# An early-fusion transformer layer: values' copies split around the turned probabilities, text statistics ahead of the patch variances, last pair turned in the scores' banks

## The edit

`v_copy` is called in two halves of two copies: the first where all four stood, the second in the next pass behind the first part of `pt_copy`. The text's eight `bn_stats`, their aggregates and the two operations behind them stand ahead of the four variances on VectorE, the power and offset that use them ahead of the masks on GpSimd, and the text's normalization ahead of two weight casts on ScalarE. The last pair is turned into banks 4 and 5, the scores' banks, so it waits for the last mask instead of the last copies of values; the outputs of the pair before go to bank 0 instead of 4.

```diff
-TEXT_EARLY = 2
-B_LAST = {NI - 3: 3, NI - 2: 4, NI - 1: 5}
+B_LAST = {NI - 3: 3, NI - 2: 0, NI - 1: 5}
 def turned_at(i):
-    return B_QA if i == NI - 1 else B_PT
+    return B_S + 2 if i == NI - 1 else B_PT
...
 # GpSimd: after the folds, ahead of the masks (moved up from behind rstd_t)
+            pool.wait_ge(lnv_ready, 1)
+            gp.tensor_tensor(rstd[:, TT:T], var1[:, TT:T], mhalf[:, 0:T - TT], ALU.pow).then_inc(text_scaled, 1)
+            pool.wait_ge(text_scaled, 1)
+            pool.wait_ge(text_mean, 1)
+            gp.tensor_tensor(text_off[:, TT:T], less_mean[:, TT:T], rstd[:, TT:T], ALU.mult).then_inc(text_scaled, 1)
             pool.wait_ge(temp_in, 16)
...
 # ScalarE: moved up from behind the two casts
+            act.wait_ge(text_scaled, 2)
+            for t in range(TT, T):
+                a.activation(hn[:, t], h[:, t], ACT.Identity, bias=text_off[:, t:t + 1], scale=rstd[:, t:t + 1]).then_inc(text_ready, 1)
             act.wait_ge(w1_in, 16)
             a.copy(w1b[:, :, :], w1i[:, :, :]).then_inc(w_cast, 1)
...
-            def v_copy(i):
+            def v_copy(i, halves=(0, 1)):
...
-                for m in range(2):
+                for m in halves:
...
                 if exists(i - 3):
-                    pt_copy(i - 3, 1)
+                    pt_copy(i - 3, 1, (0,))
+                if exists(i - 2):
+                    v_copy(i - 2, (1,))
+                if exists(i - 3):
+                    pt_copy(i - 3, 1, (1,))
...
                 if exists(i + 2):
-                    v_copy(i)
+                    v_copy(i, (0,))
...
 # VectorE
-            for t in range(TT, TT + TEXT_EARLY):
-                v.bn_stats(stats[:, t, :], h[:, t])
-            for t in range(TT):
-                variance(t)
-            for t in range(TT + TEXT_EARLY, T):
+            for t in range(TT, T):
                 ins = v.bn_stats(stats[:, t, :], h[:, t])
             then(ins)
-            dve.wait_ge(sq_summed, TT)
-            v.tensor_scalar(var_t[:, :], var_t[:, :], 1.0 / PATCH_DIM, EPS, ALU.mult, ALU.add).then_inc(var_ready, 1)
             for t in range(TT, T):
                 ins = v.bn_aggr(mv[:, t, :], stats[:, t, :])
             then(ins)
+            v.tensor_scalar(var1[:, TT:T], mv[:, TT:T, 1], EPS, None, ALU.add).then_inc(lnv_ready, 1)
             v.tensor_scalar(less_mean[:, TT:T], mv[:, TT:T, 0], -1.0, None, ALU.mult).then_inc(text_mean, 1)
-            v.tensor_scalar(var1[:, TT:T], mv[:, TT:T, 1], EPS, None, ALU.add).then_inc(lnv_ready, 1)
+            for t in range(TT):
+                variance(t)
+            dve.wait_ge(sq_summed, TT)
+            v.tensor_scalar(var_t[:, :], var_t[:, :], 1.0 / PATCH_DIM, EPS, ALU.mult, ALU.add).then_inc(var_ready, 1)
...
 # TensorE
+                if t == TT - 1:
+                    pe.wait_ge(sq_summed, TT)
...
                 if i == NI - 1:
-                    pe.wait_ge(v_ready, 2 * NI)
+                    pe.wait_ge(masked, NI)
```

More of the change, by code:

```diff
@@ L592, in _ @@
             gp.tensor_tensor(rstd_t[:, :], var_t[:, :], mhalf[:, 0:TT], ALU.pow).then_inc(rstd_ready, 1)
[L593 to L597, removed]
             for n, tiles in enumerate(TOGETHER):
@@ L704, in _ @@
             a.copy(w2b[:, :, :], w2i[:, :, :]).then_inc(w_cast, 1)
-            act.wait_ge(text_scaled, 2)
-            for t in range(TT, T):
-                a.activation(hn[:, t], h[:, t], ACT.Identity, bias=text_off[:, t:t + 1], scale=rstd[:, t:t + 1]).then_inc(text_ready, 1)
             for n in range(T):
@@ L1106, in _ @@
                 count = pairs.stop - pairs.start
-                v.tensor_copy(pt_end[:, pairs], ps[:, B_QA + 1 - n, 0:count * P].rearrange("p (j m k) -> p j m k", j=count, m=2)[:, :, :, 0:NTOK]).then_inc(pt_last, 1)
+                v.tensor_copy(pt_end[:, pairs], ps[:, turned_at(NI - 1) + 1 - n, 0:count * P].rearrange("p (j m k) -> p j m k", j=count, m=2)[:, :, :, 0:NTOK]).then_inc(pt_last, 1)
             dve.wait_ge(o_ps, NI)
```

## The program it belongs to

```python
h = tok(x)                                   # layernorm(tokens) @ W + b, 16 tokens per image
h = concatenate([h, txt], axis=1)            # 48 tokens of 192
# attention, 12 heads of 16
q, k, v = split(layernorm(h) @ w_qkv)
attn = q @ k.T * SCALE * (1 - temperature * eye)
h = h + softmax(attn) @ v @ w_proj + b_proj
# feed-forward with integer weights and a lookup table
q = clip(round(layernorm(h) / 0.02), -128, 127)
g = lut[clip(round((q @ W1.T + b1) * M1) - 10, -128, 127) + 128]
return h + ((g + 120) @ W2.T) * 1e-4 + b2
```

## Where the time went without the edit

| what | before |
|---|---|
| time, median of 3 (lowest, highest) | 141.61 us (141.6, 141.79) |
| the profiled execution: time, span | 141.73 us, 139.9 us |
| busy: PE, DVE, ACT, POOL | 125.4, 104.8, 84.6, 81.7 us |
| chain that ended last, by engine | PE 42%, DVE 23%, ACT 20%, issue 9%, POOL 2% |
| granted TensorE clock | 1.0 of full speed |
| first statistics of the text start (DVE L964) | 26.05 us |
| four variances (DVE L941), on the chain | 26.66 to 31.00 us |
| fourth patch tile out of PSUM (DVE L1026) | 38.59 us |
| first projection of attention (PE L1349) | 43.25 us |
| values' matmuls at the start of passes (PE L1423) | 61.66, 68.99, 76.32, 83.65, 90.98, 98.60 us |

### One profiled run, no edit

The page is one execution under the profiler, slowest core; times in us unless marked ns, Lnnn a source line. Parts: engine busy times, 40 slices in busy tenths (PEclk is TensorE's granted clock), DMA queues, the critical chain, the costliest instruction groups (busy, mean ns, idle before and its releaser), DMA issues.

```text
span 139.9 us, 4223 instructions
## 1 busy us (share of the span) xinstructions
PE 125.4 (90%) x1644; PEld 104.1 (74%) x1644; DVE 104.8 (75%) x274; ACT 84.6 (60%) x209; POOL 81.7 (58%) x108
## 2 busy tenths in 40 slices
PE   6989999899979978799999999999798999979960
PEld 5159876799948866778787888788587997737750
DVE  5718999998750699997897989698894589892630
ACT  0035796927793574664838392929686356998710
POOL 7992599997979065766665747473730000649450
PEclk9999999999999999999999999999999999999999
DMA  2999999990000000000000000000000000000025
GB/s 45 290 320 229 233 254 292 275 206 16 0 0 0 5 0 5 0 0 5 0 5 7 0 5 0 5 0 2 5 0 5 5 0 0 2 0 7 28 84 225
DMA packets 4934, 8.95 MB, mean 64 GB/s; under 512 B 1489, under 2 KB 2546, under 8 KB 4914
## 3 DMA queue, kind: packets, MB, share of 16 engines
q1 hardware_dynamic: 4002, 6.51, 17.7%
q10 hardware_dynamic: 912, 2.17, 5.5%
HBM read 7.50 MB, written 1.18 MB: 62 GB/s over the span
## 4 chain that ended last, share of the span: by engine, by line
PE 42%; DVE 23%; ACT 20%; issue 9%; POOL 2%; ACTq 0%; DVEq 0%; POOLq 0%
PE ps L1353 7%; ACT vb L739 7%; PE ps L1522 4%; PE ps L1349 4%; DVE ps L952 4%; PE ps L1423 4%; PE ps L1246 4%; PE ps L1509 4%; PE ps L1365 3%; DVE wa_mem L941 3%; ACT wa_mem L760 3%; DVE junk L935 3%; PE ps L1236 3%; PE ps L1402 3%; ACT hn_mem L707 3%
## 5 line engine op out<-in xcount | busy, mean ns | idle before, releaser
L614 POOL TENSOR_TENSOR xs_mem<-xs_mem,rs 128x576 f32<-128x576 f32 x15 | 17.0, 1152 | 16.0 <-DVE rs L1074 16.0
L607 POOL TENSOR_TENSOR wa_mem<-wa_mem,mx 128x576 f32<-128x576 f32 x15 | 17.3, 1152 | 8.6 <-DVE mx L1066 8.5
L760 ACT COPY wa_mem<-ps 128x192 f32<-128x192 f32 (+1 forms) x30 | 11.4, 404 | 15.1 <-PE ps L1402 14.7
L634 POOL TENSOR_TENSOR h<-h,cb 128x192 f32<-128x192 f32 x12 | 6.7, 589 | 18.1 <-ACT qb L834 18.0
L1365 PE MATMUL ps<-wqkv,hnt_mem 96*128 96x192 f32 x64 | 12.5, 338 | 1.8 <-DVE wa_mem L1052 1.0
L1402 PE MATMUL ps<-ident,xs_mem 128*128 128x128 f32 x96 | 13.2, 273 | 0.9 <-ACT xc_mem L767 0.6
L1059 DVE TENSOR_TENSOR wa_mem<-ps,dmask 128x576 f32<-128x576 f32 x16 | 12.0, 748 | 2.8 <-PE ps L1386 2.8
L1072 DVE TENSOR_REDUCE rs<-xs_mem 128x12 f32<-128x576 f32 x16 | 11.6, 723 | 2.7 <-ACT xs_mem L750 1.7
L1236 PE MATMUL ps<-ones 128*128 128x128 f32 x70 | 12.3, 331 | 1.0 <-POOL ones L520 1.0
L1353 PE MATMUL ps<-hnt_mem,wqkv 96*128 96x192 f32 x64 | 12.5, 339 | 0.0
L1309 PE MATMUL ps<-we,xt 108*128 108x192 f32 x72 | 12.1, 327 | 0.5 <-DVE we L952 0.5
(11 more groups left out here) (172 smaller groups left out, 279.0 us busy)
## 6 DMA issues: line engine op xcount, KB each, us to landing
wa_mem<-in_L_tok_W SPq DMA_DIRECT2D x14, 108.0 KB, 7.2
h<-in_txt SPq DMA_DIRECT2D x1, 768.0 KB, 8.0
wa_mem<-in_L_tok_W ACTq DMA_DIRECT2D x6, 108.0 KB, 8.0
w1i<-in_L_ffn_W SPq DMA_DIRECT2D x1, 576.0 KB, 9.1
w2i<-in_L_ffn_W SPq DMA_DIRECT2D x1, 576.0 KB, 9.0
wa_mem<-in_L_tok_W SPq DMA_DIRECT2D x7, 72.0 KB, 7.7
xs_mem<-in_x ACTq DMA_DIRECT2D x1, 432.0 KB, 5.8
xs_mem<-in_x SPq DMA_DIRECT2D x1, 432.0 KB, 6.7
```

Of the source, the lines that this page charges most:

```text
L607: gp.tensor_tensor(sm[:, buf], sm[:, buf], mx[:, buf].unsqueeze(2).broadcast_to([P, HEADS, NTOK]), ALU.subtract).then_inc(shifted, 1)
L614: gp.tensor_tensor(pr[:, i % 4, :, 0:NTOK], pr[:, i % 4, :, 0:NTOK], rs[:, buf].unsqueeze(2).broadcast_to([P, HEADS, NTOK]), ALU.mult).the ...
L760: a.copy(pt[:, buf, pairs], ps[:, bank, 0:count * P].rearrange("p (j m k) -> p j m k", j=count, m=2)[:, :, :, 0:NTOK]).then_inc(pt_ready, 1)
```

## Expected

TensorE was taken to set attention's pace, except where each pass over two image pairs ends on ScalarE. From 141.61 us, minus 1.74, minus 0.35, plus 0.75 gave 140.27 us; predicted 140.3 us, range 139.6 to 141.1.

## On the chip

Faster: a run takes 1.6% less time than it did.

The change made the kernel faster: 139.47 us (139.39 to 139.54) against 141.7 us for the kernel before in the same rounds, 2.23 us less and a ratio of 0.9843 with a 95% interval from 0.9826 to 0.986. The profiled execution took 139.54 us with a span of 137.7 us, at the full granted clock as before.

What follows compares the result with a forecast made beforehand.

Steps and rivals of the forecast that it cites:

- the copies of values: End of each attention pass: two of four copies moved behind the turned-probabilities copy remove TensorE's 0.29 us idle, six passes, 1.74 us.
- the last pair's turning: End of attention: in the scores' banks the last turning can follow the one before it, gaining 0.35 us.
- the front: Before the first projection: early text statistics make GpSimd wait, patches' power starts near 35.7 us; about 0.75 us lost.
- all other waits of a pass: In attention passes: waits besides the one at the pass end are tied to TensorE's own progress; no gain counted.
- the feared case: In the front: the whole 2.7 us of GpSimd's delay is paid, giving 142.2 us; slower was given 0.08.

## Review

### Why the prediction was right in direction and wrong in size

The forecast was 140.3 us, from 139.6 to 141.1; measured were 139.47 us. Of a gain of 2.23 us it expected about 1.3. It had three terms; by the chains of the two profiles the copies of values gave 2.09 us where it had 1.74, the last pair's turning and what stands just ahead of it 0.61 where it had 0.35, and the front took 0.53 where it had 0.75.

**The main cause of the gain is the split of the values' copies on ScalarE.** With the four copies whole again and all else as changed, the kernel took 141.54 us, 2.07 us more than the 139.47 us of the kernel after. The mechanism was forecast correctly: the copy of turned probabilities, for which TensorE's next group waits, stood behind 1.33 us of other copies; with two of them behind it, it ends before the scores do, and the two moved copies end at 83.05 us, before the projection at 83.22 us needs them.

**The step that failed is that all other waits of a pass were put at nothing, as tied to TensorE's own progress.** One of them was a wait for ScalarE, and it went with the split, which gave 0.30 us more than the forecast had. The kernel before shows it in its timeline:

```profile
94.43 0.32 ACT L760 COPY wa_mem<-ps 128x192 f32<-128x192 f32 x1 [2.48 <-PE ps L1402]
...
94.81 0.54 PE L1423 MATMUL ps<-wa_mem,vb 128*32 128x48 f32 x24 [0.32 <-ACT wa_mem L760]
```

From the projection to the next pass's mask the kernel before took 6.83 us in this pass (91.52 to 98.35), but 6.54 us in the pass ahead of it (84.19 to 90.73); the kernel after took 6.53 us (90.26 to 96.79). In that pass of the kernel before ScalarE stood idle for 2.48 us instead of 2.19 us ahead of a copy. The kernel with the copies whole has the same 2.48 us in the same pass, and no kernel with the split has it. That it goes with the whole copies is shown by that; its cause is open, as the profile names nothing that ScalarE waited for.

**The 1.74 us for the wait at the end of a pass came out nearly right by luck.** It was six passes at the idle time that the profile shows, 0.29 us. A pass became 0.36 us shorter (7.33 to 6.97 us). After the change the values' matmuls start at 82.75 us, 0.06 us before the modelled end of the scores at 82.81, so by these rows a removed wait gives its idle time and about 0.07 us of overlap with the group ahead. The Trainium skill, "Perfetto Trace Analysis", "Tensor Engine Instruction (MATMUL, LD_WEIGHTS)", says that TensorE's end times are estimated by the profiler and not observed. No run here measures a true end; the distance between starts, 0.36 us, is the safer number.

The count was one too high. Only five projections stand behind that wait, and from the first to the last pass concerned they came 1.79 us closer together (54.56 to 91.52 us before, 55.09 to 90.26 after): the two errors cancel. The sixth wait stands in the last pass, where VectorE's and GpSimd's steps for the last two pairs set the end once the wait is gone: from the mask of that pass to the last turnings the kernel before took 6.08 us (98.35 to 104.43) and the kernel after 6.01 us (96.79 to 102.80).

**The last pair's turning was sized by its idle time as well.** Forecast were 0.35 us. The two turnings took 2.07 us from the first start to the end of the second before (104.43 to 106.50) and 1.53 us after: 0.54 us. With 0.07 us from ahead of them, that is the 0.61 us. With the old banks put back alone the kernel took 139.81 us, only 0.34 us more, because the split also brings the last copies of values forward: their wait is 0.23 us then, not 0.37 us. So the two parts share a little of the gain. From the first to the output projection, before took 65.42 us, the split alone 63.15, the banks alone 64.86 (43.63 to 108.49, in the kernel with whole copies), both 62.72 us; 2.27 and 0.56 us come to 2.83, and together they gave 2.70 us.

**The front lost, as forecast, but less: 0.53 us against 0.75.** The 0.75 us was a judgement without a sum behind it. What led to it was forecast well: GpSimd has to wait for the text's statistics, and the patches' power, expected near 35.7 us, came at 35.55 instead of 32.93 us, 2.62 us later. The fourth patch tile was read out of PSUM 1.63 us later (40.22 instead of 38.59 us), and the first projection came 0.53 us later (43.78 us). So the feared case, the whole 2.7 us on the way to the end, did not come. With the old front put back the kernel took 138.98 us, 0.49 us less. That the queue of GpSimd is the reason, and not the later variances on VectorE, is shown by the kernel in which 1.82 us of mask work fills GpSimd's wait of 1.56 us: its variances are as late, and it took 138.44 us, 1.03 us less than the kernel after.

### What to carry to other kernels

When a wait between two matmul groups goes, measure the gain by the distance between starts, and expect a little more than the idle time: here 0.36 us for a shown 0.29, and 0.54 us for a shown 0.37. Before a sum takes one pass for all, compare the passes: here one of them was 0.29 us longer than the others, and the copy that came late was on the engine that the change reordered. On an in-order engine, put what another engine waits for ahead of what nobody needs yet, and check when the moved work is due. Before work is moved up in a queue, look at what its input's arrival will make the queue behind it wait for: here the early text made GpSimd idle for 1.56 us, put 1.88 us of its own work ahead of the masks, and held the patches' power back by 2.62 us. With two mask operations in that idle time the kernel took 138.44 us, against 138.98 us with the text left in its old place.

### What the runs showed of the hardware

A VectorE operation of 128x4 elements took 0.74 us where it otherwise takes 0.17 us, when a memset of GpSimd had begun 0.02 us before it: in the kernel with two mask operations in GpSimd's wait they start at 33.81 and 33.83 us, both are 0.74 us long, so it ended 0.02 us after the memset. The Trainium skill, "SBUF — State Buffer", "Terms", describes the ports that VectorE and GpSimd share as an exclusive lock, held for the whole instruction while the other engine is blocked; this row agrees with it. But in the kernel after the same operation took 0.17 us amid six copies of GpSimd, so not every GpSimd operation held it up, and no run here separates the conditions:

```profile
33.12 1.79 POOL L578 COPY dmask<-dheads 128x192 f32<-128x192 f32 x6
...
33.60 0.17 DVE L978 TENSOR_SCALAR var_t<-var_t 128x4 f32<-128x4 f32 x1
```

ScalarE lost 0.29 us in one pass of both kernels with whole copies, always the same pass, as time for which the profile shows no releaser. The DMA records of the traces have an 8 KB load of instructions (queue q14) at 95.19 and 95.47 us in these two kernels, 0.76 and 0.65 us after the late copy begins, and at 88.95 to 89.60 us in the four kernels with the split. No run tests whether the two belong together.
